# First cross-attention: exponentials with keys in rows, values in 32-column products, groups interleaved

**Profiler page.** One profiled execution on the slowest core, in us unless ns is written; L12 is line 12 of the kernel. 1 busy time (PEld: TensorE's weight loads), 2 busy tenths in 40 slices (PEclk: granted clock), 3 DMA queues, 4 the chain that ended last, 5 costly groups with the idle time before them and its releaser, 6 DMA issues. The chain is left out here.

```text
span 1786.3 us, 23189 instructions
## 1 busy us (share of the span) xinstructions
PE 1334.7 (75%) x6605; PEld 880.5 (49%) x6640; DVE 733.8 (41%) x2037; ACT 531.9 (30%) x1037; POOL 392.1 (22%) x668
## 2 busy tenths in 40 slices
PE   5588888887467677699999999667657744993960
PEld 2244333442255556476767667454345522772750
DVE  3666565661434444012222222555524621441644
ACT  1166565665332332112222222114211100220210
POOL 4322222210100000600000001614411373006025
PEclk9589898999666667899999999688865876997985
DMA  2970000000000006201111100200040031444443
GB/s 106 334 278 2 1 0 1 0 1 10 32 0 0 0 0 240 94 27 33 33 34 35 33 30 26 84 24 1 0 178 0 30 126 62 130 142 141 130 134 96
DMA packets 74350, 117.49 MB, mean 66 GB/s; under 512 B 8017, under 2 KB 63313, under 8 KB 71313
## 3 DMA queue, kind: packets, MB, share of 16 engines
q1 hardware_dynamic: 59280, 85.94, 14.0%
q0 software_dynamic: 9216, 25.18, 4.4%
q10 hardware_dynamic: 5760, 5.25, 0.8%
HBM read 66.01 MB, written 50.33 MB: 65 GB/s over the span
## 5 line engine op out<-in xcount | busy, mean ns | idle before, releaser
L463 ACT ACTIVATE att_PT<-att_ST 128x1024 f32<-128x1024 f32 (+1 forms) x192 | 148.0, 808 | 106.4 <-PE att_ST L576 59.1
L1145 ACT ACTIVATE f_work<-f_bank,f_ub 128x128 f32<-128x128 f32 x320 | 86.9, 383 | 249.3 <-PE f_bank L1409 243.1
L495 DVE CUSTOM_DVE_ANT_0 att_junk<-att_RB,att_causal_q 128x128 f32<-128x128 f32 (+3 forms) x256 | 121.0, 488 | 67.5 <-PE att_RB L558 55.9
L1418 PE MATMUL f_bank<-wd_down,f_work 128*128 x640 | 144.8, 379 | 0.9 <-ACT f_work L1145 0.9
L1398 PE MATMUL f_bank<-wu_up,f_work 128*128 x320 | 144.1, 593 | 0.7 <-DVE f_work L1234 0.7
L558 PE MATMUL att_RB<-att_kT,att_qT 96*128 96x512 bf16 (+3 forms) x384 | 127.4, 375 | 17.6 <-DVE att_mx L495 7.9
L1418 PEld LDWEIGHTS f_bank<-wd_down,f_work 128*128 128x128 f32 x640 | 118.5, 190 | 15.6 <-issue 1.2
L1110 POOL DMA_INDIRECT wu_up<-Yd,f_pos x32 | 30.9, 965 | 365.8 <-DMA Yd<-f_work 356.5
L2433 PE MATMUL f_bank<-w_w,f_xT 128*128 x384 | 98.0, 399 | 15.9 <-DVE f_xT L2291 9.8
L573 PE MATMUL att_ST<-att_qT,att_kT 128*128 128x512 bf16 (+3 forms) x353 | 104.5, 355 | 2.5 <-issue 1.0
L1240 DVE COPY f_work<-f_bank 128x512 f32<-128x512 f32 x80 | 55.4, 692 | 122.9 <-PE f_bank L1398 122.9
(11 more groups left out here) (401 smaller groups left out, 2315.9 us busy)
## 6 DMA issues: line engine op xcount, KB each, us to landing
Xd<-g_zero SPq DMA_DIRECT2D x1, 12288.0 KB, 53.3
f_xin<-Xd SPq DMA_DIRECT2D x48, 256.0 KB
Yd<-f_yo SPq DMA_DIRECT2D x48, 256.0 KB
wu_up<-up_w SPq DMA_DIRECT2D x9, 1024.0 KB, 17.8
wd_down<-down_w SPq DMA_DIRECT2D x9, 1024.0 KB, 17.8
Xd<-g_zero SPq DMA_DIRECT2D x1, 5120.0 KB, 16.7
f_work<-Xd SPq DMA_DIRECT2D x40, 128.0 KB, 2.0
Yd<-f_work ACTq DMA_DIRECT2D x40, 128.0 KB, 1.7
```

The source lines that it names most:

```text
L463: act.activation(buf[:, :, 0:w], ST[:, 2 * (k % 2):2 * (k % 2) + 2, 0:w], ACT.Exp, scale=float(HD) ** -0.5).then_inc(exp_done, 1)
L495: dve.tensor_tensor_reduce(junk[:, k % RING, 0:w], RB[:, bank, 0:w], G.causal_q[:, 512 - w:512], 1.0, LOWEST, ALU.add, ALU.max, to).then_i ...
L1145: last = act.activation(hT[:, m, :], bank[:, TB_ + m // 4, (m % 4) * P:(m % 4 + 1) * P], ACT.Gelu, bias=ub[:, ds(e, 1), m])
L1418: mm = pe.matmul(bank[:, YB + u % 2, 0:D], hT[:, m, :], W.down[:, ds(e, 1), m, :].rearrange("p o c -> p (o c)"), start=(m == 0), stop=(m = ...
```

**Timings so far.**

- timed, median of three: 1795.28 us
- profiled execution, its own time: 1788.09 us
- its span: 1786.3 us
- TensorE busy: 1334.7 us (75%)
- VectorE busy: 733.8 us (41%)
- ScalarE busy: 531.9 us (30%)
- GpSimd busy: 392.1 us (22%)
- mean granted TensorE clock: 0.821
- maxima of the scores, line 866: 32 of 682 ns
- exponentials, line 782: 32 of 629 ns
- first cast of the stage on ScalarE, line 744, waits for the loads: 9.5 us

**Computes.**

```
def _dense_bf16(x, W, b):
    return jnp.matmul(x.astype(jnp.bfloat16), W.astype(jnp.bfloat16)) + b.astype(jnp.bfloat16)
# q, k, v = _dense_bf16 of x and of the context, split in heads
scores = jnp.einsum('bhqd,bhkd->bhqk', q, k) * scale
causal = jnp.tril(jnp.ones((Lq, Ls), bool))
full_mask = causal[None, None] & (mask[:, None, None, :] > 0)
scores = jnp.where(full_mask, scores, -jnp.inf)
p = jax.nn.softmax(scores, axis=-1)
out = jnp.einsum('bhqk,bhkd->bhqd', p, v)
# out = _dense_bf16(out, Wo, bo)
x = _layernorm(x + out)
```

**Change tried.** The loads of the stage are issued at the start of self-attention, into a scope of their own. The loop over groups becomes an unrolled plan in which the steps of up to four neighbouring groups are interleaved. The scores with queries in rows now serve only for the maxima. The negated maxima are split into three bf16 parts, turned, and added to a second score product that has keys in rows, so that its exponentials are already the operand of the value product. That product has 32 output columns per pair of heads, in one of four lanes; the denominators come from products with a matrix of ones, and their reciprocals are spread to the output rows by a product. Normalising passes go to ScalarE and GpSimd. The constants for this are set on GpSimd.

```
+            X.load(sp, a)
             G.prefetch_up(sp)
...
+class Cross0:
+    SK = 64
+    HH = NH // 2
+    LOADS = 9
...
+    def load(self, sp, a):
+        for to, name in ((self.wo, "Wo"), (self.wx_f, "WX"), (self.cT_f, "ctxT"), (self.mcol_i, "mask0c")):
+            sp.dma_start(to[...], a[name]).then_inc(self.loaded, 16)
+        for n, name in enumerate(("bq", "bk")):
+            sp.dma_start(self.bcol_f[:, n, :], a[name]).then_inc(self.loaded, 16)
+        for n, name in enumerate(("bv", "bo")):
+            sp.dma_start(self.brow_f[:, n, :], a[name].partition_broadcast(P)).then_inc(self.loaded, 16)
+        sp.dma_start(self.m_i[:, :, :], a["mask0"].partition_broadcast(P)).then_inc(self.loaded, 16)
...
+XGROUPS, XJ = 4, 4
+XPAIRS = NH // 2
+def cross_plan():
+    plan = [("ty", 0, 0), ("ty", 0, 1), ("k", 0, 0), ("k", 0, 1), ("wo", 0, 0), ("wo", 0, 1), ("v", 0, 0), ("v", 0, 1),
+            ("ty", 1, 0), ("ty", 1, 1), ("xb", 0, 0), ("xb", 0, 1), ("wo", 1, 0), ("wo", 1, 1), ("tx", 0, 0),
+            ("q", 0, 0), ("q", 0, 1), ("xb", 1, 0), ("xb", 1, 1)]
+    for n in range(1, XGROUPS + 1):
+        f, e, m, z = n + 1, n, n - 1, n - 2
+        first = {0: [("ty", f, 0), ("ty", f, 1)], 1: [("ln", z, 0)], 2: [("ln", z, 1)], 3: [("tx", e, 0)],
+                 4: [("x2", z, 0)], 5: [("x2", z, 1)]}
+        second = {3: [("xb", f, 0)], 4: [("xb", f, 1)], 6: [("nm", m, 0)]}
+        steps = []
+        for k in range(XPAIRS):
+            steps += first.get(k, []) + [("s", m, k)]
+        steps += [("np", m, 0), ("q", e, 0), ("wo", f, 0), ("q", e, 1), ("wo", f, 1), ("mT", m, 0)]
+        for k in range(XPAIRS):
+            steps += second.get(k, []) + [("sT", m, k)] + [("pv", m, k - 2)] * (k >= 2)
+        steps += [("pv", m, 6), ("pv", m, 7), ("nm", m, 1), ("rc", m, 0), ("rd", m, 0), ("rd", m, 1), ("ox", m, 0), ("ox", m, 1)]
+        plan += [x for x in steps if 0 <= x[1] < XGROUPS]
+    z = XGROUPS - 1
+    return plan + [("ln", z, 0), ("ln", z, 1), ("x2", z, 0), ("x2", z, 1)]
...
+    RINGS = {"st": (0, 1, 2), "a": (3, 4)}
+    OF = {"k": "st", "v": "st", "s": "st", "sT": "st",
+          "ty": "a", "wo": "a", "tx": "a", "q": "a", "mT": "a", "rd": "a", "ox": "a"}
...
+            for u in range(2):
+                part = ones2[SK * u:SK * u + SK, :, :, :]
+                ch.link(pool.affine_select(out=part, in_=part, compare_op=ALU.not_equal, fill=1.0, base=-u,
+                                           pattern=[[-2, NP], [0, 2], [1, NH]], channel_multiplier=0))
+            pool.memset(VB[:, :, :, :, :], 0.0).then_inc(pool_set, 1)
+            pool.wait_ge(X.loaded, 16 * X.LOADS)
...
+            for n in range(3):
+                ch.link(pool.affine_select(out=sel[:, :, :, :], in_=sel[:, :, :, :], compare_op=ALU.not_equal, fill=1.0,
+                                           base=-32 * n, pattern=[[-2, NP], [-1, 2], [0, SK]], channel_multiplier=1))
+            for t in range(J):
+                ch.done(pool.affine_select(out=spread[:, t, :, :, :], in_=spread[:, t, :, :, :],
+                                           compare_op=ALU.not_equal, fill=1.0, base=-32 * t,
+                                           pattern=[[-8, KD], [-1, 8], [0, HD]], channel_multiplier=1))
+            ch.wait()
+            pool.sem_inc(pool_set, 1)
...
+            def spread_of(n, g, h):
+                p, j = g % 2, slice(2 * h, 2 * h + 2)
+                pool.wait_ge(var_ready[n], 2 * g + h + 1)
+                ch.link(pool.tensor_scalar(rstd[n][p][:, j], mv[n][p][:, j, 1], LN_EPS, None, ALU.add))
+                ch.link(pool.tensor_tensor(rstd[n][p][:, j], rstd[n][p][:, j], half[:, j], ALU.pow))
+                ch.link(pool.tensor_tensor(shift[n][p][:, j], mv[n][p][:, j, 0], rstd[n][p][:, j], ALU.mult))
+                pool.tensor_scalar(shift[n][p][:, j], shift[n][p][:, j], -1.0, None, ALU.mult).then_inc(rstd_ready[n], 1)
+            for what, g, k in PLAN:
+                if what == "ty" and k == 1 and g + 1 < NG:
+                    gather_heads(g + 1)
+                if what == "wo":
+                    spread_of(0, g, k)
+                if what == "xb":
+                    for j in (2 * k, 2 * k + 1):
+                        last = pool.tensor_scalar(G.x_sb[:, g * J + j, :], xr[0][g % 2][:, j, :], mv[0][g % 2][:, j, 0:1],
+                                                  rstd[0][g % 2][:, j:j + 1], ALU.subtract, ALU.mult)
+                    last.then_inc(x1_ready, 1)
...
+                if what == "np":
+                    drained(pool, ("s", g, NP - 1))
+                    if g >= 2:
+                        filled(pool, ("mT", g - 2, 0))
+                    m = lambda n: parts[g % 2][:, :, 32 * n:32 * n + NH]
+                    ch.link(pool.tensor_scalar(negm[:, :, :], mxs[g % 2][:, :, :], -1.0, None, ALU.mult))
+                    ch.link(pool.tensor_copy(m(0), negm[:, :, :]))
+                    ch.link(pool.tensor_tensor(rest[:, :, :], negm[:, :, :], m(0), ALU.subtract))
+                    ch.link(pool.tensor_copy(m(1), rest[:, :, :]))
+                    pool.tensor_tensor(m(2), rest[:, :, :], m(1), ALU.subtract).then_inc(parts_ready, 1)
+                if what == "ox":
+                    drained(pool, ("ox", g, k))
+                    j = slice(2 * k, 2 * k + 2)
+                    if g:
+                        pool.wait_ge(var_ready[1], 2 * (g - 1) + k + 1)
+                    pool.tensor_tensor(o1[:, j, :], o0[:, j, :], bcast(brow[:, 1, :], 1, 2),
+                                       ALU.add).then_inc(o1_ready, 1)
...
-                    if what == "s":
-                        act.wait_ge(free[bank], value + 1)
-                        act.activation(pr[:, k // 2, 512 * (k % 2):512 * (k % 2) + 512],
-                                       sub[:, k % 2, :, :].rearrange("p h c -> p (h c)"), ACT.Exp,
-                                       scale=float(HD) ** -0.5).then_inc(exp_done, 1)
...
+                if what == "mT":
+                    filled(act, step)
+                    if g >= 2:
+                        filled(act, ("sT", g - 2, NP - 1))
+                    act.activation(mT[p][:, :], Rb[bank][0:96, 0:W], ACT.Copy).then_inc(free[bank], 1)
+                if what == "sT":
+                    filled(act, step)
+                    if NP * g + k >= NPT:
+                        act.wait_ge(pv_done, NP * g + k + 1 - NPT)
+                    act.activation(PT[(NP * g + k) % NPT][:, :], R[:, bank, :], ACT.Exp, bias=kbias[:, batch(g):batch(g) + 1],
+                                   scale=float(HD) ** -0.5).then_inc(free[bank], 1)
+                if what == "nm":
+                    act.wait_ge(pv_done, NP * g + 4 * k + 4)
+                    if g:
+                        drained(act, ("rd", g - 1, k))
+                    act.activation(num[:, k, :], R[:, NUM[k], :], ACT.Copy).then_inc(num_read, 1)
+                if what == "ox":
+                    filled(act, step)
+                    if g:
+                        act.wait_ge(o1_ready, 2 * (g - 1) + k + 1)
+                    act.activation(o0[:, 2 * k:2 * k + 2, :], R[:, bank, :].rearrange("p (j c) -> p j c", j=2),
+                                   ACT.Copy).then_inc(free[bank], 1)
+                if what == "x2":
+                    act.wait_ge(rstd_ready[1], 2 * g + k + 1)
+                    for j in (2 * k, 2 * k + 1):
+                        last = act.activation(G.x_sb[:, g * J + j, :], xr[1][p][:, j, :], ACT.Identity,
+                                              bias=shift[1][p][:, j:j + 1], scale=rstd[1][p][:, j:j + 1])
+                    last.then_inc(x2_done, 1)
...
-                        ch.link(dve.tensor_reduce(top, sc3, AX_X, ALU.max))
-                        dve.tensor_tensor(sub[:, k % 2, :, :], sc3, bcast(top, 2, SK), ALU.subtract
-                                          ).then_inc(free[bank], 1)
...
+                        v = v1[:, b, :].rearrange("p (m u d) -> p m u d", u=2, d=HD)
+                        dve.tensor_copy(VB[0:SK, b, :, 0, :], v[0:SK, :, 0, :])
+                        last = dve.tensor_copy(VB[SK:P, b, :, 1, :], v[SK:P, :, 1, :])
...
+                if what == "s":
+                    filled(dve, step)
+                    if k == 0 and g >= 2:
+                        dve.wait_ge(parts_ready, g - 1)
+                    dve.tensor_reduce(mxs[p][:, k // 2, HH * (k % 2):HH * (k % 2) + HH],
+                                      R[:, bank, :].rearrange("p (h c) -> p h c", c=SK), AX_X, ALU.max
+                                      ).then_inc(free[bank], 1)
+                if what == "rc":
+                    dve.wait_ge(pv_done, NP * (g + 1))
+                    if g:
+                        filled(dve, ("rd", g - 1, 1))
+                    dve.reciprocal(rd[:, :], R[:, DEN, 0:P]).then_inc(den_read, 1)
+                if what == "rd":
+                    filled(dve, step)
+                    if g >= 2:
```

(158 more changed lines are left out.)

410 lines of the change are left out of this document (190 added, 220 removed).

**Outcome.** The kernel now needs 3.7% less time.

The kernel after takes 1728.31 us (median of 8 runs, 1723.19 to 1731.31) beside 1795.99 us for the kernel before on the same chips: a ratio of 0.9625, 95% interval 0.9604 to 0.9646, or 67.7 us less. The forecast was 1715 us, with 1688 to 1748 as its range.

What follows compares the result with a forecast made beforehand. It saw no single bound: phases and groups ran in series. Saving 88 us by overlap and 9 us by loads, mostly taken back by constants, less 10 us for drain and waits, gave about 80 us less: 1715 us, range 1688 to 1748.

Steps and rivals of the forecast that it cites:

- 32 us for a group instead of 54: In the cross-attention stage, interleaving groups was to cut each group's time from 54 us to 32 us.
- the 24 to 36 us that were estimated: TensorE's estimated work per group once groups interleave; VectorE and ScalarE were to keep some 15 us each.
- 22 us four times, 88 us: Total saving claimed from shorter groups in the stage: 4 x 22 = 88 us.
- the start at about nothing and the end at 10 us: Before the groups, constant setup offsets most of the early loads' 9 us; last-group drain and tail waits cost perhaps 10 us.
- The value and denominator products, estimated at 20 to 25 us: New TensorE products in the stage, whose 32-column lanes can overlap: 20 to 25 us in all.
- about 145 us instead of 168: TensorE's work left between 440 and 700 us, or less if dense 512-column work keeps the clock at 0.84.
- 168 less 55.5 and 24.2, plus 32, 20 to 25, and 10: TensorE: 34-column value products and probability transposes removed; turned scores, value and denominator products, and reciprocal spreading added.
- the early loads 9 us: Issuing the stage's loads during self-attention was to save about 9 us more.
- let the constants take most of it back: Longer constant setup on GpSimd, ahead of the first reciprocal deviation, was to cancel most of the loads' 9 us.
- The rival: In-order engines stall on new four-engine chains, clock 0.50, groups stay 54 us, constants add 10 us: 1805 us; slower 0.03.

**Why the prediction was right, and where its sum was off.**

**The main cause is the interleaving of groups.** The kernel went from 1795.99 to 1728.31 us, and its stage ended 68.4 us earlier. With all the new steps kept but the groups put one after the other, the kernel took 0.9983 of the time of the kernel before (0.9959 to 1.0008), and the stage ended 5.2 us earlier. With the old attention steps put in the interleaved order it took 0.9637 (0.9602 to 0.9673) and, run again, 0.9684 (0.9661 to 0.9708), and the stage ended 57.2 and 58.2 us earlier. So with the new steps the order alone is worth 63.2 us of the stage (675.2 to 612.0), since nothing else differs. With the old steps the 57.2 us hold the early loads, the moved norms and the steps of two tiles as well, which were not tried without the order and with the old steps. The exponentials with keys in rows and the 32-column products add 10 to 11 us of the stage within that order; without it, all that is new brought the 5.2 us together.

**How the order does it.** With the new steps, interleaving took TensorE's time without work in the stage from 97.2 to 53.6 us: the neighbour's steps run in the waits. Its busy time fell too, from 138.0 to 118.4 us for the same products, while the mean granted clock rose from 0.77 to 0.86. With the old steps it was the same: from 88.3 to 51.9 us without work, and from 152.1 to 131.3 us busy (clock 0.65 to 0.71).

**The prediction took 32 us for a group instead of 54: right.** The maxima of successive groups begin 54.5 us apart in the kernel before and 30.7, 30.6 and 33.1 us apart in the kernel after. TensorE is busy 25 to 26 us in each such distance, at the low end of the 24 to 36 us that were estimated.

**It then saved 22 us four times, 88 us: the term that was mis-sized.** Overlap shortens the distance between groups, and four groups have three distances. Three distances saved 69.1 us (163.5 to 94.4). The work in front of the first maximum got 4.9 us shorter, and the last group, from its first maximum to the end of the stage, got 5.6 us longer (36.6 to 42.2). The sum of these is 68.4 us. The prediction had the start at about nothing and the end at 10 us, for 80; it counted the last group as saved and charged only a part of that back.

**The value and denominator products, estimated at 20 to 25 us: wrong, 37.4 us.** The estimate let the four lanes overlap. In the kernel after, a full-width product of the turned scores stands between the first six pairs of heads of a group, and there each 512-column f32 value product runs without another lane's beside it, for 1.02 us. With the products issued in fours they took 21.2 us, as estimated, and the kernel took 0.9552 of the kernel before (0.9514 to 0.9589), 13 us less than the kernel after; the stage ended at 601.2 us. The Trainium skill, "TensorEngine Tiling (Array Packing)", Tiling Modes, Key Properties, says that "Changing tiling mode (not just tile) drains the TensorE". The 1.21 us for a pair in the mixed order, against 0.65 us in fours, are in line with it; what such a change costs by itself was not measured.

**Luck in the sums.** The prediction left TensorE with about 145 us instead of 168; its own terms add up to 150 to 155 us (168 less 55.5 and 24.2, plus 32, 20 to 25, and 10). Its new products, 62 to 67 us in all, came out at 64.3 us only because two errors met: the turned scores took 20.2 us and not 32, the value and denominator products 37.4 us and not 20 to 25. The same happened in the total. In the kernel with the products in fours, where the lanes overlap as the prediction had it, the stage is 79.2 us shorter than before, almost the 80 us of the forecast. But there the distances between groups are 28.6 us on average and not 32, which made up for counting four of them. The forecast's miss of 13 us (1715 to 1728.31 us) can be booked on either error.

**It gave the early loads 9 us and let the constants take most of it back: right in the net, wrong in the parts.** The start got 4.9 us shorter. But the loads did nothing that can be seen: issued late again, they left the first norm pass on GpSimd at 466.1 us (466.0) and the stage's end at 611.0 us (612.0). GpSimd's setup covers them. Nor did moving the constants help: with many of them done later, the first maximum came 10.6 us earlier, and the kernel took the same time (0.9632 to 0.9625), since the constants then kept GpSimd from splitting the first maxima until 481.0 us. In the kernel after it was busy 29.9 of the 34.9 us before the first maximum. The norm passes given to it took 1.22 us each; on VectorE they took 0.41. The Trainium skill, "GPSIMD Engine Reference", Engine selection, says of an elementwise pass over one tensor that it "is roughly line-rate" there; the trace does not agree for this pass with two scalars per row, at three times VectorE's time, and the trace decides.

**The rival was that the waits of the new chains keep a group at 54 us, at a clock of 0.50. The first half is what the new steps do alone.** With the groups one after the other TensorE waited, over the four groups, 27.0 us for the first norm, 26.7 us for the turned heads and 12.4 us for the split maxima, and a group took 54.6 us. The clock did not stay at 0.50 (0.74 to 0.82 by group). Giving the neighbour's steps to TensorE in those waits is what removed them.

**What stays open.** With the old steps interleaved, the third and fourth groups ran their value products at a granted clock of 0.50 (25 instructions in 5 us, 48 at 1.00). The kernel after fell too, to 0.56 at 540 to 545 us, after TensorE had been busy 3 of 5 us twice, and to 0.50 at 575 to 585 us, but it was back at 1.00 from 555 and from 590 us on. Why the clock came back with one set of steps and not with the other was not tried, so what part of the 11 us is the clock's and what part the new steps' own is not known. Nor was GpSimd's load taken away from the start, so what the 34.9 us there could become is not known either.

**What to carry to other kernels.**

When each step of a group waits for a chain of other engines, try the order before the steps: issue a neighbour's independent work in the waits, and check it by running the new steps in the old order and the old steps in the new one. Count a pipeline's gain by the distances between groups, one fewer than the groups, and add what changes in front of the first group and behind the last. Keep products that use separate column lanes next to one another, with none of full width between them, and look at what the engine with the setup work does before the first group. When busy times of several lines of one engine are added, look first whether they overlap.

**What was not expected of the hardware.**

- A 512-column f32 value product in one 32-column lane (two instructions) took 1.02 us alone. With its denominators it held TensorE 1.21 us where a turned score stood on either side; four such pairs back to back took 2.6 us together.
- GpSimd needed 1.22 us for a 128x256 f32 pass of subtract and multiply with two values per row; VectorE needed 0.41 us and ScalarE 0.59 us for the same norm.
- The 34-column products with 128x128 f32 weights, together with the transposes between them, ran at nearly twice the rate at a granted clock of 1.00 (48 in 5 us, weight loads as busy as the products) as at 0.50 (25 or 26). One weight load took 0.19 us at 1.00 (523 to 528 us) and 0.33 us at 0.50 (557 to 562 us): here the loading of weights got slower with the clock too.
